# A fused adaLN, linear-attention and ternary-FFN block on eight cores: the same calls in a new order on every engine and in the load queue

## The chip, the cores and the metric

The kernel runs on all eight cores of one Trainium2 chip. Every core runs the same program on its own 512 tokens and sends nothing to the others. The metric is device time in microseconds (us) of the slowest core; less is better. A core has TensorE (PE, matmul), VectorE (DVE), ScalarE (ACT) and GpSimd (POOL), each of which takes its instructions strictly in the order written, and SyncE (SP), which here issues every transfer from and to memory. Semaphores are the only ties between engines.

## The reference, cut to what matters

```python
mod = (silu(c) @ wmod).reshape(2, 6, 1, 256)       # sa, ca, ga, sb, cb, gb
ga = sign(ga) * maximum(abs(ga), 0.25)             # the same for gb
h = layernorm(x) * (1 + ca) + sa                   # x: (2, 2048, 256)
q, k, v, g = h @ Wq.T + bq, h @ Wk.T + bk, h @ Wv.T + bv, sigmoid(h @ Wg.T + bg)
q, k = elu(rope(q)) + 1, elu(rope(k)) + 1          # 16 heads of 16
for chunk in chunks_of_64:                         # state over the whole sequence
    S += k_c.T @ v_c;  Z += k_c.sum()
    out_c = g_c * (q_c @ S) / (q_c @ Z + 1e-6)
x = x + ga * (out @ Wo.T + bo)
h = layernorm(x) * (1 + cb) + sb
w = clip(round(W / mean(abs(W))), -1, 1) * mean(abs(W))   # up, gate and down weights
x = x + gb * ((silu(h @ wu.T) * (h @ wg.T)) @ wd.T)
```

## The kernel before

A core owns 512 of the 2,048 tokens of one batch row, as two groups of 256 tokens (numbers 6 and 7). The linear attention also needs the summed state of all tokens ahead of its own, so each core computes the keys of up to six prefix groups (0 to 5) again, with zeroed rows where nothing lies ahead. The groups are taken in the sequence `ORDER = (0, 1, 2, 6, 3, 4, 5, 7)`. A group number below is a place in that sequence where a call has `k` for its argument (`turn_rows`, `normalise`, `modulate_first`, `norm_low`, `norm_high`, `tile_stats`).

Products are made with each operand split into a high and a low f16 part, so a projection of one group is 12 matmuls of 256 columns and two for the bias.

**First stage, per group.** `tile_stats` and `mean_var` (DVE), `norm_factors` (POOL), `normalise` (ACT), `turn_rows` (PE, transposes), `modulate_first` (ACT, L540), `norm_high` (DVE, L716) and `norm_low` (POOL, L364) make the normalised, modulated and split rows.

**Second stage, ten units.** A unit `u` is one group's keys, or, for the two own groups, its queries: units 0, 1, 2 are the keys of groups 0, 1, 2; units 3 and 4 are group 6 (k, q); 5, 6, 7 are the keys of groups 3, 4, 5; 8 and 9 are group 7 (k, q). Each goes through `project_unit` (PE), `rotate` (DVE, L731 and L733), `add_rope` (POOL, L358), for units 0 to 4 `cut_above` (DVE, L740), `exp` (ACT) and `elu_one` (DVE, L753). There are two buffers, so `rotate(u)` waits for `elu_one(u - 2)`. `sum_prefix(g)` (PE, L1215) adds a prefix group's outer product to a sum in PSUM; the sixth closes the stage.

**Weights on the side.** `gate_row` (PE, L1127), `gate_magnitudes` (ACT) and `gate_signs` (DVE) make the gates from `wmod`; `output_weights` (POOL, L381) multiplies `w_out` by them. `sum_abs` (ACT), `mean_magnitudes` (PE, L1135) and `scales` (DVE) give the ternary scales; then each half of an FFN weight goes through `clip` (DVE, L849), `excess` (POOL, L400) and `ternary` (ACT, L517), or through `compare` (DVE, L856 and L858).

**Attention and FFN.** `prefix_sums`, `prefix_state`, `numerator`, `gate_num`, `divide`, `turn_output`, `attention_high`, `attention_low`, `project_output`, `residual`, `inverse_std`, `normalise_second`, `turn_norm` and `modulate` follow for each own group, then `up_gate` (PE, L1348 and L1349), `silu`, `silu_gate`, `split_hidden` and `down` (PE). The first `up_gate` needs the up and gate weights in ternary form, of which `ternary(3)` is the last.

No planner works at run time: the order is five lists of calls, one for each engine, written by hand in the five engine blocks, the loads of SP among them. An instruction that waits holds up everything behind it in its list.

## Time and profile before

| | |
|---|---|
| median of 3 runs (lowest, highest) | 116.77 us (116.36, 116.97) |
| span of the profiled execution, slowest core (5) | 115.2 us |
| that median less this span | 1.57 us |
| spans of the eight cores | 110.3 to 115.2 us |
| PE, DVE, POOL, ACT busy | 91.0, 79.5, 68.6, 59.6 us |
| read from memory | 8.74 MB, all of it within the first 37 us |

The span runs from the first to the last instruction of one core. The profile gives no separate time for its own execution; what lies around the span is taken as the 1.57 us by which the median of the runs shown exceeds it. No engine is busy all the time, so a busy share alone doesn't say what bounds the kernel; the waits and their places do.

### The profile page before, as it was taken

How to read it: one execution, taken by the hardware profiler on the slowest of the kernel's cores; microseconds unless marked ns; L12 is line 12 of the kernel's file. 1: busy time of each engine (PE TensorE's matmuls, PEld its weight loads, DVE VectorE, ACT ScalarE, POOL GpSimd, SP SyncE). 2: the span in 40 equal slices, each digit the busy share in tenths (PEclk: the TensorE clock that was granted, in tenths of full speed). 3: DMA queues.
4: the chain of work that ended last, by engine and by line, in shares of the span. 5: the costliest groups of instructions: out<-in, count | busy, mean ns of one | idle time of the engine just before them, and what ended most of it. 6: DMA issues, size and time to landing. Idle time of an engine off the chain costs nothing.

```text
span 115.2 us, 2109 instructions; the slowest of 8 cores (110.3 to 115.2 us)
## 1 busy us (share of the span) xinstructions
PE 91.0 (79%) x780; PEld 74.4 (65%) x780; DVE 79.5 (69%) x182; ACT 59.6 (52%) x106; POOL 68.6 (60%) x74
## 2 busy tenths in 40 slices
PE   0029949999899399949999998296739899999980
PEld 0029926666798278837888876274537787888860
DVE  0400993969989998494499892877798897932632
ACT  4007404769984947940815472069517347946400
POOL 7030004648799289071399899699647652798540
PEclk9999999999999967995999999958985999999999
DMA  3899999999961000000000000000000000000023
GB/s 73 114 298 297 153 284 349 314 282 324 301 213 43 3 0 0 6 0 0 0 0 0 6 3 0 6 0 0 0 0 0 9 0 0 0 6 0 0 71 111
DMA packets 5246, 9.40 MB, mean 82 GB/s; under 512 B 370, under 2 KB 2802, under 8 KB 5236
## 3 DMA queue, kind: packets, MB, share of 16 engines
q1 hardware_dynamic: 5236, 9.27, 27.8%
q8 instruction: 6, 0.10, 0.3%
q14 instruction: 4, 0.03, 0.1%
HBM read 8.74 MB, written 0.52 MB: 80 GB/s over the span
## 4 chain that ended last, share of the span: by engine, by line
PE 44%; DVE 21%; ACT 10%; issue 8%; POOL 7%; DMA 5%; SPq 1%; ACTq 0%; DVEq 0%; POOLq 0%
PE bank L1215 6%; PE bank L1348 6%; DMA wmod<-in_w_mod_a 5%; PE bank L1349 5%; PE bank L1140 4%; PE bank L1105 3%; PE bank L1367 3%; PE bank L1369 3%; DVE k_pre L753 3%; POOL rot L358 3%; ACT o L540 3%; DVE neg L740 2%; PE bank L1170 2%; POOL state L375 2%; PE bank L1174 2%
## 5 line engine op out<-in xcount | busy, mean ns | idle before, releaser
L358 POOL TENSOR_TENSOR rot<-rot,neg 128x512 f32<-128x512 f32 x10 | 15.0, 1499 | 6.7 <-DVE neg L733 6.7
L1170 PE MATMUL bank<-wa_hi,n_hi 128*128 128x256 f16 x56 | 16.6, 296 | 2.0 <-DVE n_lo L719 1.6
L1174 PE MATMUL bank<-wa_hi,n_lo 128*128 128x256 f16 x56 | 16.8, 300 | 0.0
L1172 PE MATMUL bank<-wa_lo,n_hi 128*128 128x256 f16 x56 | 16.7, 298 | 0.0
L348 POOL TENSOR_TENSOR rstd<-var_s,minus_half 128x4 f32<-128x4 f32 (+1 forms) x5 | 6.0, 1200 | 15.2 <-DVE var_s L711 15.2
L1348 PE MATMUL bank<-n_hi,w 128*128 128x256 f16 x64 | 14.3, 273 | 0.6 <-DVE n_lo L935 0.6
L1349 PE MATMUL bank<-n_lo,w 128*128 128x256 f16 x64 | 14.2, 272 | 0.0
L1215 PE MATMUL bank<-k_pre,n 128*128 128x256 f32 x48 | 13.4, 430 | 0.2 <-DVE k_pre L753 0.2
L364 POOL TENSOR_TENSOR n_lo<-o,n_hi 128x512 f16<-128x512 f32 x7 | 9.1, 1297 | 7.2 <-DVE n_hi L716 7.2
L400 POOL TENSOR_TENSOR wf<-wf,x_sb 128x1024 f32<-128x1024 f32 x4 | 10.0, 2494 | 3.2 <-DVE x_sb L849 3.2
L410 POOL TENSOR_TENSOR hid_lo<-n 128x512 f16<-128x512 f32 x7 | 9.1, 1323 | 4.6 <-ACT n L612 4.6
L1105 PE MATMUL bank<-silu_c,wmod 128*128 128x1 f32 x32 | 5.4, 299 | 7.9 <-DMA wmod<-in_w_mod_a 7.9
L1215 PEld LDWEIGHTS bank<-k_pre,n 128*128 128x128 f32 x48 | 9.9, 217 | 2.0 <-DVE k_pre L753 0.6
L1105 PEld LDWEIGHTS bank<-silu_c,wmod 128*128 128x128 f32 x32 | 5.4, 261 | 7.9 <-DMA wmod<-in_w_mod_a 7.9
L942 DVE SCALAR_TENSOR_TENSOR n<-n,bank 128x512 f32<-128x512 f32 x8 | 5.5, 685 | 5.1 <-PE bank L1349 3.4
L731 DVE TENSOR_TENSOR rot<-bank,rope 128x512 f32<-128x512 f32 x10 | 6.9, 688 | 3.0 <-PE bank L1178 2.2
L581 ACT ACTIVATE n<-x_sb,offset,rstd 128x256 f32<-128x256 f32 x16 | 8.6, 592 | 0.5 <-POOL offset L352 0.5
L607 ACT ACTIVATE n<-bank,silu_scale 128x512 f32<-128x512 f32 x8 | 5.5, 684 | 5.8 <-PE bank L1349 4.9
L1140 PE MATMUL bank<-small,n 128*128 128x128 f32 x32 | 6.7, 341 | 2.1 <-ACT n L581 2.1
L1170 PEld LDWEIGHTS bank<-wa_hi,n_hi 128*128 128x128 f16 x56 | 5.9, 105 | 3.5 <-DVE n_lo L719 1.9
L1140 PEld LDWEIGHTS bank<-small,n 128*128 128x128 f32 x32 | 4.9, 180 | 4.5 <-issue 2.5
L702 DVE BATCH_NORM_STATS2 stats<-x_sb 128x6 f32<-128x256 f32 x16 | 5.7, 414 | 2.7 <-DMA x_sb<-in_x 2.6
(144 smaller groups left out, 236.4 us busy)
## 6 DMA issues: line engine op xcount, KB each, us to landing
x_sb<-in_x SPq DMA_DIRECT2D x8, 256.0 KB, 11.8
wmod<-in_w_mod_b SPq DMA_DIRECT2D x1, 1024.0 KB, 14.1
wf<-in_w_up SPq DMA_DIRECT2D x1, 1024.0 KB, 15.5
wf<-in_w_gate SPq DMA_DIRECT2D x1, 1024.0 KB, 17.1
wf<-in_w_down SPq DMA_DIRECT2D x1, 1024.0 KB, 19.1
wa<-in_w_vqg SPq DMA_DIRECT2D x1, 768.0 KB, 13.0
wmod<-in_w_mod_a SPq DMA_DIRECT2D x1, 512.0 KB, 6.2
wa<-in_w_k SPq DMA_DIRECT2D x1, 256.0 KB, 7.2
```

The source lines that it names most:

```text
L358: nc.gpsimd.tensor_tensor(pairs(rot[:, u % 2]), pairs(rot[:, u % 2]), pairs(neg[:, u % 2])[:, :, ::-1], ALU.add)\
L364: nc.gpsimd.tensor_tensor(n1_lo[:, ORDER[k]], h32[:, k % 2], n1_hi[:, ORDER[k]], ALU.subtract).then_inc(n1_lo_made, 1)
L400: nc.gpsimd.tensor_tensor(wf_cut[n], wf_cut[n], clipped[:, m % 3], ALU.subtract).then_inc(excess_made, 1)
L410: nc.gpsimd.tensor_tensor(hid_lo[:, i, 2 * p:2 * p + 2], hid[:, p], hid_hi[:, i, 2 * p:2 * p + 2], ALU.subtract)\
L1105: last = nc.tensor.matmul(dst[:, c, n:n + 1], wmod[:, kk, col:col + P], silu_c[:, kk:kk + 1], start=kk == 0, stop=kk == DC - 1)
L1140: last = nc.tensor.transpose(dst[:, c], src[:, c * P:(c + 1) * P], ident)
L1170: nc.tensor.matmul(dst[:, s], n1_hi[:, g, c, toks], wa_hi[:, c, cols], start=s == 0 and c == 0, stop=False, skip_group_check=True)
L1172: nc.tensor.matmul(dst[:, s], n1_hi[:, g, c, toks], wa_lo[:, c, cols], start=False, stop=False, skip_group_check=True)
L1174: nc.tensor.matmul(dst[:, s], n1_lo[:, g, c, toks], wa_hi[:, c, cols], start=False, stop=False, skip_group_check=True)
L1215: last = nc.tensor.matmul(ps_m[:, c], n1[:, TILES * g + s, c * P:(c + 1) * P], k_pre[:, n % 2, s], start=n == 0 and s == 0 and c == 0, sto ...
L1348: nc.tensor.matmul(dst[:, e], w[:, c, ee], h2_hi[:, i, c], start=c == 0, stop=False)
L1349: last = nc.tensor.matmul(dst[:, e], w[:, c, ee], h2_lo[:, i, c], start=False, stop=c == DC - 1)
```

## The change

Nothing is added, removed or resized: each engine makes the same calls with the same arguments and waits, and SP issues the same 19 input loads. Only the sequences differ. Lines of the changed file stand three further down than before (L716 becomes L719). The core of the diff:

```diff
             chunked = lambda w: w.rearrange("(c p) n -> p c n", p=P)
+            load_x(ORDER[0])
             sp.dma_start(small[:], small_t).then_inc(s_small, 16)
-            load_x(ORDER[0])
             sp.dma_start(wmod[:, :, 0:2 * D], chunked(w_mod_a)).then_inc(s_wmod_a, 16)
-            sp.dma_start(wa32[:, :, K], chunked(w_k)).then_inc(s_wk, 16)
-            sp.wait_ge(ba_zeroed, 1)
-            sp.dma_start(ba[::BIAS_ROWS // 2], b_attn.broadcast_to([2, 4 * D])).then_inc(s_ba, 16)
             load_x(ORDER[1])
             load_x(ORDER[2])
+            load_biases()
+            sp.dma_start(wa32[:, :, K], chunked(w_k)).then_inc(s_wk, 16)
+            load_x(ORDER[3])
+            load_x(ORDER[4])
+            sp.dma_start(wa32[:, :, D:4 * D], chunked(w_vqg)).then_inc(s_wvqg, 16)
             sp.dma_start(rope[:], rope_t).then_inc(s_rope, 16)
...
             sp.dma_start(wmod[:, :, 2 * D:6 * D], chunked(w_mod_b)).then_inc(s_wmod_b, 16)
+            sp.dma_start(wo32[:], chunked(w_out)).then_inc(s_wo, 16)
+            sp.dma_start(bo_rows[:], b_out.broadcast_to([P, D])).then_inc(s_wo, 16)
...
 # GpSimd
             norm_low(3)
+            norm_low(4)
+            add_rope(1)
+            output_weights()
             add_rope(2)
...
             add_rope(6)
-            output_weights()
+            add_rope(7)
             add_state(0, 0)
             add_state(0, 1)
             add_state(0, 2)
-            add_rope(7)
+            add_state(0, 3)
             add_rope(8)
...
 # ScalarE
             normalise(4)
+            weights_high()
             modulate_first(3)
             exp(0)
+            modulate_first(4)
+            normalise(5)
+            value_bias()
+            gate_magnitudes()
...
 # VectorE
+            value_weights()
             rotate(5)
-            output_bias()
             cut_above(4)
             add_abs()
-            norm_high(6)
+            second_columns()
             scales()
             elu_one(4)
+            clip(1)
             norm_high(7)
-            clip(1)
             rotate(6)
             elu_one(5)
+            rotate(7)
+            output_bias()
             mask_state(0, 0)
             mask_state(0, 1)
-            rotate(7)
-            value_weights()
             elu_one(6)
             rotate(8)
-            clip(2)
             elu_one(7)
             rotate(9)
+            clip(2)
+            mask_prefix()
             elu_one(8)
...
 # TensorE
             keep_busy(6)
+            turn_rows(1)
+            turn_rows(2)
             project_unit(0, "k")
             sum_value_bias()
-            turn_rows(1)
-            turn_rows(2)
-            gate_row()
+            project_unit(1, "k")
             turn_rows(3)
-            project_unit(1, "k")
             turn_rows(4)
             project_unit(2, "k")
+            gate_row()
...
             mean_magnitudes()
+            turn_rows(7)
+            sum_kv(0)
             sum_prefix(2)
...
             prefix_state()
+            project_values(1)
             numerator(0)
             sum_kv(1)
+            project_gate(1)
             turn_output(0, 0)
-            project_gate(1)
             turn_output(0, 1)
...
             up_gate(1, 1)
+            up_gate(1, 2)
+            up_gate(1, 3)
             down(0, 0)
```

The first of three places is VectorE in the middle of the second stage, from the last call of `scales` on. Before, L753 is `elu_one(4)`, L716 `norm_high(7)`, L849 `clip(1)`, and L731 with L733 `rotate(6)`:

```order
L840 TENSOR_TENSOR prod3<-prod3,scale3 128x1
L753 SCALAR_TENSOR_TENSOR q_own<-rot,neg 128x512
L716 CAST n1_hi<-o 128x512
L849 TENSOR_SCALAR x_sb<-wf32,thr 128x1024
L731 TENSOR_TENSOR rot<-bank5,rope 128x512
L733 TENSOR_TENSOR neg<-bank5,rope 128x512
L753 SCALAR_TENSOR_TENSOR k_pre<-rot,neg 128x512
L868 TENSOR_TENSOR kv_m<-bank7,mask 128x272
```

The same place in the changed kernel:

```order
L843 TENSOR_TENSOR prod3<-prod3,scale3 128x1
L756 SCALAR_TENSOR_TENSOR q_own<-rot,neg 128x512
L852 TENSOR_SCALAR x_sb<-wf32,thr 128x1024
L719 CAST n1_hi<-o 128x512
L734 TENSOR_TENSOR rot<-bank5,rope 128x512
L736 TENSOR_TENSOR neg<-bank5,rope 128x512
L756 SCALAR_TENSOR_TENSOR k_pre<-rot,neg 128x512
L734 TENSOR_TENSOR rot<-bank1,rope 128x512
```

The last `norm_high` and the first `clip` changed places, and the rotation of unit 7 follows that of unit 6 without the two masks of the attention state (L868) between them.

The second place is TensorE early on, from the end of `project_unit(0)`. Before, L1114 and L1117 are `sum_value_bias`, L1140 x8 is `turn_rows(1)` and `(2)`, L1127 `gate_row`, the next L1140 `turn_rows(3)`:

```order
L1178 MATMUL bank<-bias_a,pick 128x256 x2
L1114 MATMUL bank<-ba,s_n_row 128x256
L1117 MATMUL bank<-wa,sa_rows 128x256 x2
L1140 MATMUL bank<-small,n 128x128 x8
L1127 MATMUL bank<-wmod,silu_rows 128x512 x2
L1140 MATMUL bank<-small,n 128x128 x4
L1170 MATMUL bank<-wa_hi,n_hi 128x256
```

In the changed kernel the same place reads:

```order
L1181 MATMUL bank<-bias_a,pick 128x256 x2
L1117 MATMUL bank<-ba,s_n_row 128x256
L1120 MATMUL bank<-wa,sa_rows 128x256 x2
L1173 MATMUL bank<-wa_hi,n_hi 128x256
L1175 MATMUL bank<-wa_lo,n_hi 128x256
L1177 MATMUL bank<-wa_hi,n_lo 128x256
L1173 MATMUL bank<-wa_hi,n_hi 128x256
```

The second projection now follows the value bias at once; its transposes moved ahead of the first projection, and the gate row behind the third.

The third place is GpSimd late in the second stage. Before, the first L358 is `add_rope(6)`, L381 `output_weights`, L375 `add_state`, L358 x2 `add_rope(7)` and `(8)`, L387 `output_split`:

```order
L358 TENSOR_TENSOR rot<-rot,neg 128x512
L381 TENSOR_TENSOR wo_scaled<-wo,gates 128x512
L375 TENSOR_TENSOR state<-state,kv_m 128x136 x3
L358 TENSOR_TENSOR rot<-rot,neg 128x512 x2
L375 TENSOR_TENSOR state<-state,kv_m 128x136
L387 TENSOR_TENSOR wo_lo<-wo_scaled,wo_hi 128x512
L393 TENSOR_TENSOR x_sb<-x_sb,bo_gated 128x512
```

In the changed kernel (L390 is `output_split`, L361 x2 `add_rope(6)` and `(7)`, L378 `add_state`, L403 `excess(1)`):

```order
L390 TENSOR_TENSOR wo_lo<-wo_scaled,wo_hi 128x512
L361 TENSOR_TENSOR rot<-rot,neg 128x512 x2
L378 TENSOR_TENSOR state<-state,kv_m 128x136 x4
L361 TENSOR_TENSOR rot<-rot,neg 128x512 x2
L403 TENSOR_TENSOR wf<-wf,x_sb 128x1024
L396 TENSOR_TENSOR x_sb<-x_sb,bo_gated 128x512
L378 TENSOR_TENSOR state<-state,kv_m 128x136
```

The rope addition of unit 7 follows that of unit 6 at once, ahead of all state additions, and `output_weights` has moved up to before `add_rope(2)`.

## Rows read from the trace of the kernel before

**Rows 1.** The page: span.
```profile
span 115.2 us, 2109 instructions; the slowest of 8 cores (110.3 to 115.2 us)
```

**Rows 2.** VectorE in order of time: start, us, instruction, [idle before <-releaser].
```profile
28.25 0.41 DVE L740 TENSOR_SCALAR neg<-rot 128x512 f32<-128x512 f32 x1
...
47.63 0.69 DVE L731 TENSOR_TENSOR rot<-bank,rope 128x512 f32<-128x512 f32 x1 [1.89 <-PE bank L1178]
...
49.17 1.49 DVE L740 TENSOR_SCALAR neg<-rot 128x512 f32<-128x512 f32 x1
...
56.20 0.43 DVE L716 CAST n_hi<-o 128x512 f16<-128x512 f32 x1 [2.91 <-ACT o L540]
...
57.27 0.68 DVE L731 TENSOR_TENSOR rot<-bank,rope 128x512 f32<-128x512 f32 x1
...
61.57 1.27 DVE L802 SCALAR_TENSOR_TENSOR wv_sum<-wa,cv_scale,wv_bias 128x256 f32<-128x256 f32 x2
```

**Rows 3.** TensorE in order of time, 40 to 78.
```profile
40.30 0.84 PE L1140 MATMUL bank<-small,n 128*128 128x128 f32 x4 [1.85 <-ACT n L581]
...
51.02 3.28 PE L1215 MATMUL bank<-k_pre,n 128*128 128x256 f32 x8
...
74.70 0.44 PE L1140 MATMUL bank<-small,o 128*128 128x128 f32 x2 [2.13 <-DVE o L893]
...
77.53 0.64 PE L1140 MATMUL bank<-small,o 128*128 128x128 f32 x2
```

**Rows 4.** Stretch: busy us (instructions) of PE, PEld, DVE, ACT, POOL; PEclk, DMA share, GB/s.
```profile
52.00:56.00 4.00, 4.00 (x20) 3.28 (x19) 1.26 (x6) 0.85 (x2) 0.28 (x1) 0.63 0.00 0
```

**Rows 5.** The closing chain: ACT, DVE, POOL and PE in order of time.
```profile
69.60 0.60 ACT L574 ACTIVATE m_sum<-bank 128x512 f32<-128x512 f32 x1 [1.25 <-PE bank L1215]
...
85.22 0.81 DVE L849 TENSOR_SCALAR x_sb<-wf,thr 128x1024 f32<-128x1024 f32 x1
...
86.11 2.46 POOL L400 TENSOR_TENSOR wf<-wf,x_sb 128x1024 f32<-128x1024 f32 x1 [1.46 <-DVE x_sb L849]
...
88.59 1.06 ACT L517 ACTIVATE w<-wf 128x1024 f16<-128x1024 f32 x1 [0.45 <-POOL wf L400]
...
89.86 0.27 PE L1348 MATMUL bank<-n_hi,w 128*128 128x256 f16 x1 [0.43 <-DVE n_lo L935]
```

**Rows 6.** TensorE in order of time, 16 to 33.
```profile
16.81 0.39 PE L1170 MATMUL bank<-wa_hi,n_hi 128*128 128x256 f16 x1 [1.65 <-DVE n_lo L719]
...
19.91 1.22 PE L1114 MATMUL bank<-ba,s_n_row 1*128 1x256 f32 x2
...
22.92 1.68 PE L1140 MATMUL bank<-small,n 128*128 128x128 f32 x8
24.44 1.88 PE L1127 MATMUL bank<-wmod,silu_rows 128*128 128x512 f32 x4
...
29.73 0.28 PE L1170 MATMUL bank<-wa_hi,n_hi 128*128 128x256 f16 x1 [0.35 <-POOL n_lo L364]
...
31.27 1.84 PE L1105 MATMUL bank<-silu_c,wmod 128*128 128x1 f32 x16
```

**Rows 7.** Groups by line and shape: busy us, mean ns of one, idle before.
```profile
L358 POOL TENSOR_TENSOR rot<-rot,neg 128x512 f32<-128x512 f32 x10 | 15.0, 1499 | 6.7 <-DVE neg L733 6.7
L753 DVE SCALAR_TENSOR_TENSOR k_pre<-rot,neg 128x512 f32<-128x512 f32 x6 | 6.1, 1014 | 0.4 <-ACT neg L552 0.4
```

**Rows 8.** SP's queue in order of time: the issue of the key weights.
```profile
2.11 0.47 SPq L297 DMA_DIRECT2D wa<-in_w_k  x1
```

**Rows 9.** DMA: rate in the 40 slices; KB and us to landing of the key weights.
```profile
GB/s 73 114 298 297 153 284 349 314 282 324 301 213 43 3 0 0 6 0 0 0 0 0 6 3 0 6 0 0 0 0 0 9 0 0 0 6 0 0 71 111
...
wa<-in_w_k SPq DMA_DIRECT2D x1, 256.0 KB, 7.2
```

**Rows 10.** GpSimd in order of time, 60 to 63.
```profile
60.24 1.26 POOL L381 TENSOR_TENSOR wo_scaled<-wo,gates 128x512 f32<-128x512 f32 x1
61.48 1.69 POOL L375 TENSOR_TENSOR state<-state,kv_m 128x136 f32<-128x136 f32 x3
```

More of the change, by code:

```diff
@@ L441, in _ @@
             add_state(0, 2)
-            add_rope(7)
+            add_state(0, 3)
             add_rope(8)
-            add_state(0, 3)
-            output_split()
+            add_rope(9)
+            excess(1)
             bias_residual(0)
-            excess(1)
             add_state(1, 0)
+            excess(2)
             add_state(1, 1)
-            add_rope(9)
             add_state(1, 2)
             add_state(1, 3)
-            excess(2)
             inverse_std(0, 0)
@@ L457, in _ @@
             excess(3)
-            excess(5)
             inverse_std(1, 0)
@@ L462, in _ @@
             split_hidden(0, 1)
+            excess(5)
             split_hidden(0, 2)
@@ L658, in _ @@
             exp(7)
+            gate_tanh(0)
+            prefix_sums()
+            exp(8)
             values(1)
-            output_high()
-            exp(8)
-            prefix_sums()
+            exp(9)
             attention_high(0, 0)
-            exp(9)
-            load_silu()
-            gate_tanh(1)
             attention_high(0, 1)
             ternary(1)
+            gate_tanh(1)
             queries(1)
+            load_silu()
             ternary(2)
@@ L977, in _ @@
             key_weights_low()
-            bias_low()
-            tile_stats(1)
-            tile_stats(2)
+            tile_stats(3)
             norm_high(0)
-            mean_var(1)
-            tile_stats(3)
+            spread_condition()
             tile_stats(4)
             mean_var(2)
-            weights_low(0)
+            bias_low()
+            norm_high(1)
+            norm_high(2)
             rotate(0)
-            weights_low(1)
-            norm_high(1)
             tile_stats(5)
@@ L991, in _ @@
             tile_stats(6)
-            tile_stats(7)
-            mean_var(3)
-            norm_high(2)
-            cut_above(0)
-            rotate(1)
-            norm_high(3)
-            elu_one(0)
-            rotate(2)
-            norm_high(4)
-            second_columns()
-            cut_above(1)
+            mean_var(3)
+            weights_low(0)
+            cut_above(0)
+            weights_low(1)
+            elu_one(0)
+            norm_high(3)
+            norm_high(4)
+            rotate(1)
@@ L1003, in _ @@
+            rotate(2)
+            gate_signs()
+            cut_above(1)
+            elu_one(1)
+            rotate(3)
+            cut_above(2)
+            tile_stats(7)
             mean_var(4)
-            elu_one(1)
-            cut_above(2)
-            rotate(3)
             elu_one(2)
+            cut_above(3)
+            norm_high(5)
+            norm_high(6)
             rotate(4)
-            norm_high(5)
-            cut_above(3)
-            gate_signs()
             elu_one(3)
+            value_weights()
@@ L1422, in _ @@
             turn_output(1, 0)
+            turn_output(1, 1)
             turn_norm(0, 0)
-            turn_output(1, 1)
             turn_norm(0, 1)
@@ L1429, in _ @@
             up_gate(0, 1)
-            up_gate(0, 2)
             turn_norm(1, 0)
             turn_norm(1, 1)
+            up_gate(0, 2)
             up_gate(0, 3)
@@ L1435, in _ @@
             up_gate(1, 1)
+            up_gate(1, 2)
+            up_gate(1, 3)
             down(0, 0)
-            up_gate(1, 2)
             down(0, 1)
-            up_gate(1, 3)
             down(0, 2)
```

114 lines of the change are left out of this document (52 added, 62 removed).

## The prediction, made before the changed kernel ran

> **What bounds the kernel now.** I first read the chain of waits, then each engine in order of time, then the stretches. No engine is the bound throughout: the core falls into stages, and the time is set where the chain passes from one to the next. So I follow three moments. The first is the start of a unit's `rotate` on VectorE. The second, T, is the end of the last `sum_prefix`, when ScalarE may copy the sum: 69.60 [rows 5]. The third, U, is the first `up_gate` at 89.86 [rows 5]. From U to the end the changed kernel has the same matmuls to do, and they leave TensorE almost no room.
>
> Up to T, ten units pass through VectorE, and VectorE stands still twice over work whose place in a list was bad [rows 2]. Before `rotate(5)`, at 47.63, it waited 1.89 for a projection. TensorE was late with that one, since it had itself waited 1.85 at 40.30 for normalised rows [rows 3]. Before 56.20 it waited 2.91 in `norm_high(7)`, with `clip(1)` and `rotate(6)` ready behind it. The rows for it come out of `turn_rows(7)`, which TensorE put behind a `sum_prefix` that took 3.28 [rows 3]; the granted clock of that stretch is 0.63, a mean of the lower level (1.2 GHz) and the full one (2.4 GHz) [rows 4]. So from `rotate(5)` to `rotate(6)`, 47.63 to 57.27, 9.64 us pass.
>
> From T to U 20.26 us pass, and the last four steps are serial: `clip(3)` starts at 85.22, then come `excess(3)` with 2.46, `ternary(3)` with 1.06, and `up_gate` [rows 5]. U is 4.64 after the start of that clip, and the normalised rows of the FFN arrive at nearly the same time.
>
> **The change, part by part.** No instruction is added or dropped, so each term is a wait that goes or comes.
>
> *Start to `rotate(0)`: no gain.* The key weights landed at 2.11 + 7.2 = 9.3 [rows 8, 9]. They are now behind two more loads of x and the biases, 520 KB. At the 298 and 153 GB/s of the slices there [rows 9] that is 1.7 to 3.4 us, so 11.0 to 12.7. The first projection starts at 16.81 [rows 6] and needs them with two short conversions in between; at either bound they hide behind the modulation, whose own load has not moved. The transposes of places 1 and 2 now come ahead of this projection, in time that TensorE otherwise spends on filler or idle. I leave 16.81 as it is; bounds: 1.5 earlier, 1.5 later.
>
> *Third key projection: 2.5 earlier.* It started at 29.73 [rows 6]. After the value bias, at 22.92, stood eight transposes (1.68) and the gate row (1.88). In the new order the second projection follows at 22.92. At the lower level a projection takes 19.91 - 16.81 = 3.1, and at the full one 31.27 - 29.73 = 1.54 [rows 6]. With 1.68 for the transposes of places 3 and 4, the third starts at 27.7 if the level stays low, at 25.3 if it rises at once. I take 27.2, near the first, since the level rose only at about 27 before. The gate row follows it, and its consumers (`gate_signs`, and behind that `output_weights` on GpSimd) come later than the row did: VectorE runs `gate_signs` after `rotate(2)` now, and `add_rope(2)` is queued behind `output_weights`, 1.26 [rows 10]. That 1.26 falls in the time in which VectorE has unit 1 to finish; if it didn't, `rotate(4)` would be 1.3 later.
>
> *To `rotate(5)`: 2.3 earlier, 45.3.* The 2.5 of lead and the 1.89 of idle time go; `value_weights`, two instructions of 1.27 [rows 2] with a smaller one of 0.6 ahead of them, now stands before `rotate(5)`, which is 1.9 later for it. 2.5 + 1.9 - 1.9 = 2.5, of which I take 2.3. Bounds: 0 (the lead is lost on ScalarE's longer list) and 4.
>
> *To `rotate(6)`: 3.6 more, 51.3.* Of the 9.64, the wait of 2.91 goes: `norm_high(7)` stands behind `elu_one(4)` and `clip(1)`, which ran after or beside that wait, and `turn_rows(7)` ahead of `sum_prefix(2)`. `norm_high(6)` and `output_bias`, 0.4 each, leave the interval, and the column scales, 0.2, come in. 9.64 - 2.91 - 0.84 + 0.2 = 6.1, rounded with a shorter wait for `mean_magnitudes` to 6.0. Bounds: 1.0 (the wait stays, only the 0.8 moves) and 4.5.
>
> *To T: 1.6 more, T = 62.1.* From `rotate(6)` to T it was 69.60 - 57.27 = 12.33. `value_weights` (1.9) and `clip(2)` (0.8) leave the interval on VectorE, and on GpSimd `output_weights` and three state additions, 1.26 + 1.69 [rows 10], no longer stand between `add_rope(6)` and `add_rope(7)`. Only part of that counts, since TensorE is next: from 27.2 it has ten projections of 1.54, six prefix sums of about 1.8 (half of 3.28 is 1.64, and the others of the trace are near 1.9) and some 5.6 of smaller work (1.84 of it the second `mod_columns` [rows 6]), together 31.8. That ends at 59.0 without a single wait, so I take 62.1, with 3 us of waits. Bounds: 60 and 66.
>
> *T to U: 0.9 less, 19.4.* `project_values(1)` now stands ahead of `numerator(0)`: +1.54. In return `project_gate(1)` no longer lies between the two `turn_output` of group 6, which started at 74.70 and 77.53 [rows 3]; one transposition is 0.44, so 2.4 goes. The two changes lie on the same chain: 1.54 - 2.4 = -0.9. Bounds: -3 (the table load of `load_silu`, moved behind `attention_high(0, 1)`, counts too) and +1.5 (`excess(2)`, like `excess(3)` 2.46, stands now between the first and second state addition of group 7, and the wait for it ends last).
>
> *U to the end: none.* 115.2 - 89.86 = 25.3 [rows 1, 5]. `down(0, 0)` and its fellows go behind all `up_gate`, with their total on TensorE unchanged; `ternary(5)` goes later and is needed only by the first `down`, which goes later too.
>
> **Sum.** T 69.6 - 2.3 - 3.6 - 1.6 = 62.1; U 62.1 + 19.4 = 81.5; end 81.5 + 25.3 = 106.8. Against 115.2 that is 8.4 less. The median of the runs shown is 1.57 above the profiled span; with that kept, the time is **108.4 us**.
>
> **A rule that speaks against it.** VectorE's `cut_above`, which reads and writes SBUF, takes 0.41 where GpSimd rests and 1.49 where an addition runs on GpSimd [rows 2]; `elu_one`, with two inputs in SBUF, has a mean of 1.01 [rows 7], and a product of `rotate` of the same size, which reads PSUM, takes 0.69 [rows 2]. The Trainium skill states this (SBUF — State Buffer, Who interferes with whom): VectorE in a two-port mode, or with two inputs in SBUF, and GpSimd share a pair of ports as an exclusive lock, and the one that issues second blocks until the first is done. The trace agrees, with those numbers. By that rule a denser schedule meets the lock more often, which the first rival takes up.
>
> **The rivals.**
> 1. *The freed time turns into waits between VectorE and GpSimd.* Between the third projection and T stand 18 such VectorE instructions (four `cut_above`, seven `elu_one` and, of the same kind, seven `norm_high`), beside GpSimd's additions of 1.5 each [rows 7]. Before, one of them lost about 0.3 on the average (1.01 less 0.69). If they lose half an addition, 0.75, T is 18 x 0.45 = 8 later at most, and about half of that once TensorE's own 3 us of waits are taken off: +4, **112.4**. For it: GpSimd has as much to do in 8 us less. Against it: VectorE's idle times, not the locked ones, are the longest in the list of waits.
> 2. *Better than that:* the lead of early TensorE and the shorter T to U both come in at their bounds, 1.5 and 2 more: **104.5**.
> 3. *Slower, through the clock.* TensorE has 31.8 us of work between 27.2 and 62.1 at the full level and 3 us of room, so it is nearly the bound itself. If its new order brings more idle times like the 1.85 of before, after which it ran some 4 us at the lower level [rows 3, 4], every microsecond of work in such a stretch takes two. With a share f of the 31.8 at the lower level and no other wait, TensorE reaches T at 59.0 + 31.8 f. From f = 1/3 on, T is back at 69.6 and the kernel no faster; at f = 0.45, T is 73.3 and the time 73.3 + 19.4 + 25.3 + 1.6 = **119.6**. Against it: the new order has fewer idle times on TensorE.
> 4. *No change:* U is held by `clip(3)`, `excess(3)` and `ternary(3)`, and these wait for something that has not moved. Nothing in the trace is of that kind but the weights' loads, which land within 37 us. **116.8**.
>
> **How the numbers follow.** Forecast (105 to 111): 0.59. Rival 1 (111 to 115): 0.18. Rival 2 (below 105): 0.07. Rival 4: 0.05. Rival 3: 0.11. The likeliest gives 108.4. The range 104.0 to 113.5 holds the forecast, most of rivals 1 and 2, and leaves out about 0.2. A measurement of this kernel tells some 0.5% from no change. Faster by more than that are the forecast and rivals 1 and 2, 0.84; within it 0.05; slower 0.11.
>
> **What would show it.** In the profile of the changed kernel: the third key projection at about 27; no wait before the last `norm_high`; `rotate(6)` at about 51 and the copy of the prefix sum at about 62; `up_gate` at about 81.5, right behind `ternary(3)`; 25.3 from there to the end. Wrong would be a `rotate(6)` later than 54 with VectorE busy throughout (rival 1), a granted clock under 0.8 over most of 27 to 62 (rival 3), or a span from T to U above 21 with GpSimd's `excess(2)` as what ends last.

## The result, and the profile after

The changed kernel takes **107.38 us** (median of five runs). One of the five, of 147.92, ran with a lower granted clock on all cores and is left out of the ratio, as a few longer runs of other kernels are; the other four lie between 106.41 and 107.69. Against the kernel before this is a ratio of **0.928, 95% interval 0.919 to 0.938**. The forecast was 108.4, faster.

The span falls from 115.2 [rows 1] to 105.5:

```profile
span 105.5 us, 2109 instructions; the slowest of 8 cores (101.6 to 105.5 us)
```

TensorE of that core in order of time (start, us, instruction, idle before and its releaser). L1173 is the projections, L1181 their bias, L1117 and L1120 the value bias, L1130 the gate row, L1138 `mean_magnitudes`, L1218 `sum_prefix`:

```profile
16.15 0.28 PE L1173 MATMUL bank<-wa_hi,n_hi 128*128 128x256 f16 x1 [0.18 <-DVE n_lo L722]
...
18.88 0.39 PE L1181 MATMUL bank<-bias_a,pick 128*128 128x256 f16 x2 [1.25 <-DVE bias_a L794]
19.20 0.69 PE L1117 MATMUL bank<-ba,s_n_row 1*128 1x256 f32 x2
19.83 1.13 PE L1120 MATMUL bank<-wa,sa_rows 128*128 128x256 f32 x4
...
25.36 1.88 PE L1130 MATMUL bank<-wmod,silu_rows 128*128 128x512 f32 x4
...
44.59 0.35 PE L1138 MATMUL bank<-scale,mean_mat 128*128 128x3 f32 x2 [1.46 <-DVE sb_shift L820]
...
46.00 3.55 PE L1218 MATMUL bank<-k_pre,n 128*128 128x256 f32 x8
```

The first projection starts only 0.7 earlier than in [rows 6], but TensorE had been idle for 0.18 ahead of it, not 1.65. The value bias, which was 1.22 for its first line there, is 0.69. And the `sum_prefix` behind `mean_magnitudes` takes 3.55, as the same call took 3.28 in [rows 3].

VectorE, the rows that answer to [rows 2]: the starts of `rotate(5)`, `(6)` and `(7)` (L734), and `mask_prefix` (L876):

```profile
41.10 0.68 DVE L734 TENSOR_TENSOR rot<-bank,rope 128x512 f32<-128x512 f32 x1
...
47.30 0.68 DVE L734 TENSOR_TENSOR rot<-bank,rope 128x512 f32<-128x512 f32 x1
...
51.68 0.69 DVE L734 TENSOR_TENSOR rot<-bank,rope 128x512 f32<-128x512 f32 x1 [2.50 <-PE bank L1181]
...
61.46 0.30 DVE L876 TENSOR_TENSOR pre_state<-bank,mask 128x136 f32<-128x136 f32 x1 [2.00 <-PE bank L1261]
```

The waits of 1.89 and 2.91 that the kernel before had are gone. A new one of 2.50 stands before `rotate(7)`, and it ends with TensorE: 46.00 + 3.55 puts the sum's end at about 49.5, and the projection behind it comes late.

The stretches of TensorE there (columns as in [rows 4]) show its granted clock in the eighth column: 0.78 and 0.79, means of the full level and the lower one:

```profile
44.00:48.00 4.00, 3.41 (x43) 2.85 (x44) 3.39 (x15) 2.80 (x5) 0.54 (x1) 0.78 0.00 0
48.00:52.00 4.00, 4.00 (x27) 3.34 (x26) 1.50 (x3) 0.55 (x1) 3.42 (x3) 0.79 0.00 0
```

The closing chain, as in [rows 5]: T on ScalarE, `excess(3)` on GpSimd, `ternary(3)` on ScalarE, U on TensorE:

```profile
60.03 0.60 ACT L577 ACTIVATE m_sum<-bank 128x512 f32<-128x512 f32 x1 [3.78 <-PE bank L1218]
...
76.07 2.45 POOL L403 TENSOR_TENSOR wf<-wf,x_sb 128x1024 f32<-128x1024 f32 x1 [1.74 <-DVE x_sb L852]
...
78.55 1.06 ACT L520 ACTIVATE w<-wf 128x1024 f16<-128x1024 f32 x1 [0.45 <-POOL wf L403]
...
79.81 0.37 PE L1351 MATMUL bank<-n_hi,w 128*128 128x256 f16 x1 [0.20 <-issue]
```

T is 60.03 and U 79.81.

**One core is not the program.** The slowest core of a profile differs from the others in the clock that it was granted and in its waits, so I read the same points on all eight cores of each profile. The table gives medians over the eight: the first start, the third key projection, then the lengths of the steps between `rotate` starts (r0, r2, r5, r6), T and U, and U itself; times of runs in the last column.

| kernel | first | third | first-r0 | r0-r2 | r2-r5 | r5-r6 | r6-T | T-U | U | time |
|---|---|---|---|---|---|---|---|---|---|---|
| before | 16.69 | 29.28 | 3.47 | 11.50 | 13.17 | 9.64 | 12.33 | 20.25 | 87.47 | 116.77 |
| changed | 16.17 | 23.30 | 2.88 | 8.68 | 12.91 | 6.21 | 11.04 | 19.79 | 78.22 | 107.38 |
| e1, loads undone | 18.36 | 27.62 | 3.39 | 9.16 | 15.51 | 6.21 | 11.85 | 19.79 | 84.55 | 114.19 |
| e2, TensorE front undone | 15.71 | 26.71 | 8.21 | 7.66 | 13.04 | 6.20 | 11.04 | 19.78 | 82.02 | 112.17 |
| e9, loads alone | 17.24 | 33.16 | 3.09 | 15.71 | 13.08 | 8.50 | 12.34 | 21.08 | 93.66 | 124.80 |
| e3, middle undone | 16.32 | 23.39 | 2.88 | 8.67 | 12.91 | 8.28 | 11.21 | 19.79 | 79.97 | 109.54 |
| e8, middle alone | 16.99 | 28.84 | 3.21 | 11.18 | 13.16 | 6.64 | 13.15 | 22.22 | 87.81 | 117.79 |
| e10, e8 and `excess(2)` | 16.74 | 28.11 | 3.44 | 10.06 | 13.16 | 6.64 | 13.16 | 22.79 | 86.80 | 116.54 |
| e4, sum ahead | 16.48 | 23.11 | 2.38 | 8.67 | 12.90 | 6.23 | 10.38 | 20.12 | 77.10 | 107.22 |
| e5, front filled | 16.40 | 22.82 | 2.10 | 8.85 | 12.91 | 6.20 | 11.24 | 19.79 | 77.73 | 107.09 |
| e7, e4 and e5 | 17.13 | 23.38 | 1.86 | 8.59 | 12.92 | 6.22 | 10.38 | 20.12 | 77.31 | 106.33 |
| e6, tail filled | 16.40 | 23.30 | 2.63 | 8.66 | 12.91 | 6.20 | 11.04 | 21.71 | 79.56 | 109.99 |
| e11, `clip(3)` ahead | 17.32 | 23.48 | 1.86 | 8.66 | 12.91 | 6.22 | 10.37 | 22.07 | 79.47 | 108.14 |
| e12, `excess(3)` held | 16.84 | 22.89 | 1.85 | 8.66 | 12.90 | 6.23 | 10.38 | 21.48 | 78.24 | 107.62 |

From before to changed, the medians say where the 9.2 us by which U is earlier came from: 1.1 up to the first `rotate`, 2.8 from there to `rotate(2)`, 0.3, 3.4 to `rotate(6)`, 1.3 to T, and 0.5 to U.

### The profile page after: what moved, and what is told of

The parts are those of the page before. It is cut to its first block, busy times and chain, and to the rows that moved or that the text cites. A ratio compares the mean times of both kernels' runs of the same rounds, so it can differ in the third digit from the quotient of the medians.

```text
span 105.5 us, 2109 instructions; the slowest of 8 cores (101.6 to 105.5 us)
## 1 busy us (share of the span) xinstructions
PE 85.4 (81%) x780; PEld 71.1 (67%) x780; DVE 76.7 (73%) x182; ACT 60.0 (57%) x106; POOL 67.0 (64%) x74
## 4 chain that ended last, share of the span: by engine, by line
PE 39%; DVE 31%; DMA 10%; POOL 7%; issue 5%; ACT 3%; SPq 3%; DVEq 0%; ACTq 0%
DMA x_sb<-in_x 10%; PE bank L1218 8%; PE bank L1351 5%; PE bank L1352 5%; DVE stats L705 3%; PE bank L1370 3%; PE bank L1372 3%; DVE neg L743 2%; DVE rot L734 2%; POOL n_lo L367 2%; DVE neg L736 2%; DVE k_pre L756 2%; PE bank L1143 2%; DVE n_hi L719 2%; PE bank L1173 2%
## 5 line engine op out<-in xcount | busy, mean ns | idle before, releaser
L1173 PE MATMUL bank<-wa_hi,n_hi 128*128 128x256 f16 x56 | 15.3, 273 | 0.8 <-POOL n_lo L367 0.5
L1177 PE MATMUL bank<-wa_hi,n_lo 128*128 128x256 f16 x56 | 15.3, 272 | 0.0
L1175 PE MATMUL bank<-wa_lo,n_hi 128*128 128x256 f16 x56 | 15.3, 272 | 0.0
L361 POOL TENSOR_TENSOR rot<-rot,neg 128x512 f32<-128x512 f32 x10 | 13.7, 1383 | 2.0 <-DVE neg L736 2.0
L351 POOL TENSOR_TENSOR rstd<-var_s,minus_half 128x4 f32<-128x4 f32 (+1 forms) x5 | 6.6, 1322 | 11.7 <-DVE var_s L714 11.6
L1218 PE MATMUL bank<-k_pre,n 128*128 128x256 f32 x48 | 12.7, 420 | 0.0
L413 POOL TENSOR_TENSOR hid_lo<-n 128x512 f16<-128x512 f32 x7 | 8.3, 1217 | 6.2 <-ACT n L615 6.2
L367 POOL TENSOR_TENSOR n_lo<-o,n_hi 128x512 f16<-128x512 f32 x7 | 8.2, 1191 | 5.2 <-DVE n_hi L719 5.2
L1218 PEld LDWEIGHTS bank<-k_pre,n 128*128 128x128 f32 x48 | 9.7, 208 | 1.5
L403 POOL TENSOR_TENSOR wf<-wf,x_sb 128x1024 f32<-128x1024 f32 x4 | 9.5, 2385 | 1.7 <-DVE x_sb L852 1.7
L705 DVE BATCH_NORM_STATS2 stats<-x_sb 128x6 f32<-128x256 f32 x16 | 5.9, 415 | 5.3 <-DMA x_sb<-in_x 5.3
L734 DVE TENSOR_TENSOR rot<-bank,rope 128x512 f32<-128x512 f32 x10 | 6.9, 686 | 2.8 <-PE bank L1181 2.5
L1351 PEld LDWEIGHTS bank<-n_hi,w 128*128 128x128 f16 x64 | 6.3, 98 | 1.9 <-DVE n_lo L938 0.6
L1173 PEld LDWEIGHTS bank<-wa_hi,n_hi 128*128 128x128 f16 x56 | 5.5, 99 | 2.5 <-POOL n_lo L367 0.9
L1372 PE MATMUL bank<-w,hid_lo 128*128 128x256 f16 x32 | 7.0, 273 | 0.0
```

Of the source, the lines that this page charges most:

```text
L361: nc.gpsimd.tensor_tensor(pairs(rot[:, u % 2]), pairs(rot[:, u % 2]), pairs(neg[:, u % 2])[:, :, ::-1], ALU.add)\
L367: nc.gpsimd.tensor_tensor(n1_lo[:, ORDER[k]], h32[:, k % 2], n1_hi[:, ORDER[k]], ALU.subtract).then_inc(n1_lo_made, 1)
L403: nc.gpsimd.tensor_tensor(wf_cut[n], wf_cut[n], clipped[:, m % 3], ALU.subtract).then_inc(excess_made, 1)
L705: nc.vector.bn_stats(stats[:, TILES * k + s], x_sb[:, TILES * g + s]).then_inc(ln_stats, 1)
L1173: nc.tensor.matmul(dst[:, s], n1_hi[:, g, c, toks], wa_hi[:, c, cols], start=s == 0 and c == 0, stop=False, skip_group_check=True)
L1175: nc.tensor.matmul(dst[:, s], n1_hi[:, g, c, toks], wa_lo[:, c, cols], start=False, stop=False, skip_group_check=True)
```

## The experiments

e2, e3, e8 and e9 ran together (the kernel before took 115.8 there), then e4, e5, e6 and e10 (116.1), then e1, e7 and e11 (116.7), and e12 alone (120.5). The last two groups ran on other chips, so a difference of 1 us between groups settles nothing.

### Where the early lead comes from: e2, e9, e1

**e2** is the changed kernel with the old front of TensorE's list:

```diff
-            turn_rows(1)
-            turn_rows(2)
             project_unit(0, "k")
             sum_value_bias()
-            project_unit(1, "k")
+            turn_rows(1)
+            turn_rows(2)
+            gate_row()
             turn_rows(3)
+            project_unit(1, "k")
             turn_rows(4)
             project_unit(2, "k")
-            gate_row()
```

> The changed kernel with TensorE's old front: first projection, value bias, transposes of places 1 and 2, gate row, then the second projection. All other lists stay new. Theory A (most of the lead at rotate(5), 41.1 against 47.6, comes from TensorE's new front, which starts its projections 0.2 us after the transposes and runs them in steps of 0.11 us): TensorE has idle time again before the first projection, its steps are 0.21 us until about 26, the third projection starts at about 28 instead of 23.8, rotate(5) at 43.5 to 45.5, time 109.5 to 112. Theory L (the new order of loads and of VectorE's list gave the lead): third projection at 25 at most, time 107 to 108.5.

Measured: 112.17 (111.91 to 112.32), 4.8 above the changed kernel, just above the range of Theory A. VectorE shows why (its slowest core, in order of time; L719 is `norm_high(1)`, L734 `rotate(0)`):

```profile
25.30 0.43 DVE L719 CAST n_hi<-o 128x512 f16<-128x512 f32 x1 [5.76 <-ACT o L543]
...
27.16 0.68 DVE L734 TENSOR_TENSOR rot<-bank,rope 128x512 f32<-128x512 f32 x1
```

The new list of VectorE runs `norm_high(1)` and `(2)` ahead of `rotate(0)`. With the transposes behind the value bias again, their rows are 5.76 late, and everything is queued behind that. So undoing TensorE's new front costs 4.8 with the other lists new; the lists of the two engines hang together.

**e9** is the kernel before with the new order of its 21 loads alone (the load part of the diff of the change):

> The kernel before with nothing changed but the order of loads, which is the new one. Theory A: the first projection stays at 16.5 to 17, rotate(5) within 1 us of 47.6, time 116 to 117.5. Theory L: first projection 1 us earlier or its steps at 0.11 us, rotate(5) at 45 or less, time 112 to 114.5.

Measured: 124.80, ratio 1.062 (1.051 to 1.073): **slower**, which neither expectation allowed. On VectorE of its slowest core (this L705 is the first instruction of `tile_stats(7)`):

```profile
28.94 0.75 DVE L705 BATCH_NORM_STATS2 stats<-x_sb 128x6 f32<-128x256 f32 x2 [4.43 <-DMA x_sb<-in_x]
```

The new order loads the x of the last place behind `w_up` and the mask. The old list of VectorE asks for it before `rotate(1)`, the new one after `cut_above(2)`, 7.7 us later (34.66 against 27.00 for `rotate(1)` in the changed kernel's profile). Of the 6.2 by which U is later than in the kernel before, 4.2 lie in this step (r0-r2).

**e1** is the reverse: the changed kernel with the load order of before.

> The changed kernel with the load order of before. In that order the x of the fifth place (tile_stats(4)) has 1,024 KB more ahead of it, 3.4 us at the 300 GB/s of the slices there. Theory (the new loads are a part of the early lead): tile_stats(4), which now runs at 16.2, waits for x until about 19.6, bias_low and rotate(0) behind it go 3 us later, and the time is 109.5 to 110.5. Rival (VectorE had slack there, the order of the engines alone gives the lead): rotate(1) within 1 us of the changed kernel's, 107 to 108.

Measured: 114.19 median (112.65 to 115.24), ratio 0.984 (0.977 to 0.991): some 6.5 above the changed kernel, over twice what the theory said, and far from the rival. The table has the start 2.2 later (its `tile_stats(1)` and `(2)` get their x behind the key weights again) and, as expected, `tile_stats(4)` waits, until 19.11 on the slowest core. A second loss of 2.6 lies between `rotate(2)` and `rotate(5)`, and was not in the expectation. VectorE and GpSimd of that core, in order of time (lines as in the kernel before: L381 is `output_weights`, L358 `add_rope(2)` and `(3)`, L740 `cut_above(2)`):

```profile
19.11 0.75 DVE L702 BATCH_NORM_STATS2 stats<-x_sb 128x6 f32<-128x256 f32 x2 [1.25 <-DMA x_sb<-in_x]
...
36.93 1.27 POOL L381 TENSOR_TENSOR wo_scaled<-wo,gates 128x512 f32<-128x512 f32 x1 [3.01 <-DMA bo_rows<-in_b_out]
38.16 2.49 POOL L358 TENSOR_TENSOR rot<-rot,neg 128x512 f32<-128x512 f32 x2
...
39.46 1.48 DVE L740 TENSOR_SCALAR neg<-rot 128x512 f32<-128x512 f32 x1 [1.86 <-POOL rot L358]
```

`output_weights` moved up in GpSimd's list, and the output weights and their bias are the last loads of the old order. GpSimd waits 3.01 for them with `add_rope(2)` behind. So loads and lists are one change: the lists alone keep 1.6% of the 7.2%, and the loads alone make the kernel slower.

### The middle: e3 and e8

**e3** is the changed kernel with two moves of the middle undone, `norm_high(7)` on VectorE and `turn_rows(7)` with `sum_kv(0)` on TensorE; **e8** makes such moves in the kernel before. For e3:

```diff
+            norm_high(7)
             clip(1)
-            norm_high(7)
...
+            sum_prefix(2)
             turn_rows(7)
             sum_kv(0)
-            sum_prefix(2)
```

> The changed kernel with norm_high(7) back ahead of clip(1) and turn_rows(7) and sum_kv(0) back behind sum_prefix(2). Theory of the prediction (the wait of VectorE in norm_high(7) was worth 3.6 us of the time): rotate(6) at 50.3 to 51.5 instead of 47.3, time 109.5 to 111. Rival P (from here to T the bound is TensorE, and the wait only moved: rotate(7) waited 2.5 us for its projection): rotate(6) as late as that, but the sixth sum_prefix ends within 1 us of 60.0 and the time is 107 to 108.5.

Measured: 109.54, ratio 0.942 (0.934 to 0.951), 2.2 above the changed kernel, as the theory said. r5-r6 is 8.28 in place of 6.21 on the median core, T to U unchanged, so the 2.07 stay in the time. The wait that returns on VectorE is 1.98, before `norm_high(7)`, on every core (here the slowest):

```profile
50.09 0.43 DVE L719 CAST n_hi<-o 128x512 f16<-128x512 f32 x1 [1.98 <-ACT o L543]
```

For e8, `norm_high(7)` behind `clip(1)` and `turn_rows(7)` ahead of `sum_prefix(2)` in the kernel before:

> The kernel before with only these two moves: norm_high(7) behind clip(1) on VectorE, turn_rows(7) ahead of sum_prefix(2) on TensorE. Theory of the prediction: no wait in norm_high(7), rotate(6) at 54 instead of 57.3, time 113 to 114.5. Rival P: rotate(6) at 54, the wait comes back at rotate(7) or later, time 115.5 to 117.

Measured: 117.79 (115.37 to 118.75): no gain. r5-r6 falls from 9.64 to 6.64 and T comes 1.6 earlier, but T to U grows from 20.25 to 22.22 on the median core (23.6 on the slowest), and U is where it was.

**e10** tested one cause. On three cores of e8, its slowest among them, `elu_one(9)` met `excess(2)` on GpSimd and took 2.83, where it takes 0.95 on the other five:

```profile
74.22 3.32 POOL L400 TENSOR_TENSOR wf<-wf,x_sb 128x1024 f32<-128x1024 f32 x1
75.26 2.83 DVE L753 SCALAR_TENSOR_TENSOR q_own<-rot,neg 128x512 f32<-128x512 f32 x1
```

It moves `excess(2)` behind that:

```diff
-            excess(2)
...
             bias_residual(1)
+            excess(2)
```

> The kernel before with the two moves of the middle (norm_high(7) behind clip(1), turn_rows(7) ahead of sum_prefix(2)) and excess(2) moved behind bias_residual(1) on GpSimd. With the two moves alone, T came 3.3 us earlier and up_gate did not, and elu_one(9) took 2.83 us beside excess(2). Theory E (the lock between the two engines gave the gain back): elu_one(9) takes 0.7 to 1.0, up_gate at 87.5 to 88.5 instead of 90.0, time 113 to 114.5. Rival (something else holds this stretch, such as the queries of group 7): up_gate within 0.7 us of 90, time 115 to 116.5.

Measured: 116.54 (115.35 to 118.22), no gain that can be told. `elu_one(9)` takes 0.95 again on every core, and T to U is still 22.79. That does not clear the meeting, since the edit only moved it: on each core one of the two products of the division of group 7 (L893) now takes 1.09 to 2.55, where both together take 0.69 in the kernel before. On core 1:

```profile
79.89 2.55 POOL L400 TENSOR_TENSOR wf<-wf,x_sb 128x1024 f32<-128x1024 f32 x1
79.90 2.83 DVE L893 TENSOR_TENSOR o<-gated,rden 128x256 f32<-128x256 f32 x2
```

The trace of the kernel before shows a second cause. Its cores 0 and 3 reached T 5.3 and 5.7 us ahead of its slowest core, yet needed 22.2 and 22.4 from T to U where the other six needed 20.25. Core 0 and core 1 reached T at 64.28 and 64.33, and U at 86.49 and 84.58. Their stretches (columns as in [rows 4]), first core 0:

```profile
74.00:78.00 4.00, 2.32 (x12) 1.61 (x12) 2.92 (x10) 2.08 (x5) 2.62 (x3) 0.56 0.00 0
78.00:82.00 4.00, 2.09 (x65) 1.89 (x65) 1.95 (x10) 0.88 (x1) 1.76 (x2) 0.50 0.00 0
```

Then core 1:

```profile
74.00:78.00 4.00, 2.28 (x74) 1.99 (x74) 2.96 (x10) 3.01 (x5) 3.06 (x3) 1.00 0.00 0
78.00:82.00 4.00, 2.09 (x21) 1.82 (x14) 3.26 (x11) 0.73 (x2) 2.54 (x3) 0.76 0.00 0
```

The same list takes 1.9 longer where the lower level (0.50) covers 74 to 82. The 24 cores of the kernel before, e8 and e9, which have the same lists behind T, agree: on twelve the granted clock is 0.50 from 12 to 20 us behind T (seven of them in e8), and they need 21.97 to 23.64; the other twelve need at most 21.16. Among the twelve at 0.50, the four with the long `elu_one(9)` are those that need 23.6. So what e8 had left of its gain at T, 1.6, went to the lower level, about 2 us on seven of its cores, and on three of them another 1.4 to 1.7 went to the meeting. Why the level falls there was not shown, since no run here holds the clock. In the changed kernel T to U is 19.79 on each of its eight cores.

### Two small waits: e4, e5, e7

**e4** puts `sum_prefix(2)` ahead of `mean_magnitudes`, so that TensorE works where it waited 1.46; **e5** takes `bias_low` and `norm_high(0)` ahead of `tile_stats(3)`, whose x is late (`spread_condition`, which the expectation of e7 names, stays behind it). The edit of e4, then that of e5:

```diff
+            sum_prefix(2)
             mean_magnitudes()
             turn_rows(7)
             sum_kv(0)
-            sum_prefix(2)
```

```diff
             key_weights_low()
+            bias_low()
+            norm_high(0)
             tile_stats(3)
-            norm_high(0)
             spread_condition()
             tile_stats(4)
             mean_var(2)
-            bias_low()
```

> The changed kernel with sum_prefix(2) moved ahead of mean_magnitudes on TensorE, into the 1.46 us that TensorE waited there. Theory C (that wait costs twice, as idle time and through the lower clock after it, where the next sum_prefix took 3.55 us instead of 1.9): the wait is gone, the matmuls stay at the full level from 44 to 52, the projection that rotate(7) waits for is about 3 us earlier, the copy of the prefix sum at 57 to 58.5 instead of 60.0, time 105 to 106. Rival D (VectorE bounds the stretch anyway): the copy at 59.5 to 60.5, time 107 to 108.

> The changed kernel with bias_low and norm_high(0) ahead of tile_stats(3) on VectorE, so that neither waits for the fourth load of x. Theory: the first projection no longer waits 1.25 us for its bias, rotate(0) at 18.1 instead of 19.5, rotate(5) at 40, time 106 to 107. Rival: norm_factors(2), normalise(3) and the lists behind it depend on the load anyway, rotate(5) stays within 0.5 of 41.1 and the time is 107 to 108.

Measured: 107.22 (ratio 0.929, 0.920 to 0.937) and 107.09 (105.57 to 107.97), neither of which can be told from the changed kernel's 107.38. Yet each did its step: r6-T is 10.38 to 10.39 on all eight cores with e4, where the changed kernel has 11.04 on seven and 12.73 on the slowest; first-r0 falls from 2.88 to 2.10 with e5. With e4 the two sums run together on TensorE, 3.62 on seven cores, and on the slowest 4.13 (granted clock 0.81 from 44 to 46), in place of 1.89 and 3.55 on the slowest core of the changed kernel:

```profile
42.88 4.13 PE L1218 MATMUL bank<-k_pre,n 128*128 128x256 f32 x16
```

The time is the slowest core's, and with either edit alone some core still met the other's loss. The front has one of its own. On the four slowest cores of the changed kernel (1, 3, 4 and 7) TensorE waits 1.25 for the bias of the first projection, and behind it the granted clock falls on three of them, to 0.60 to 0.70 from 20 to 24. On core 1 (columns as in [rows 4]):

```profile
20.00:24.00 4.00, 3.71 (x17) 2.40 (x17) 3.93 (x12) 3.54 (x6) 3.81 (x6) 0.60 0.92 235
```

With e5 the second projection runs at the full step of 0.11 on all eight cores. **e7** has both edits:

> The changed kernel with both sum_prefix(2) ahead of mean_magnitudes on TensorE and bias_low, spread_condition ahead of tile_stats(3) on VectorE. Theory (each of the two gave its gain on its own stretch, but the slowest core was held by the other one): on all eight cores rotate(0) follows the first projection within 2.7, rotate(6) to T is 10.4 where some cores had 12.7, the slowest core ends 1 to 1.5 earlier, and the time is 106.0 (105.2 to 106.5). Rival (the start of the first projection, or VectorE, sets the slowest core anyway): 107.2, as each gave alone.

Measured: **106.33** (105.94 to 106.86, six runs), ratio 0.923 (0.915 to 0.930), the fastest kernel of the study. r6-T is 10.38 and first-r0 1.86 on the median core. The interval still overlaps that of the changed kernel, so the 1.0 may be real and is not settled. On two cores, the slowest among them, first-r0 is 2.95 and 3.11, above the 2.7 that was expected: there the matmuls of the first projection are 0.21 apart, as on six cores of the kernel before.

### Filling VectorE's last wait: e6, e11, e12

VectorE waits 2.00 before `mask_prefix`. **e6** puts `compare(0)` there, and `excess(2)` ahead of the first state addition of group 7:

```diff
 # GpSimd
             bias_residual(0)
+            excess(2)
             add_state(1, 0)
-            excess(2)
...
 # VectorE
             clip(2)
+            compare(0)
             mask_prefix()
...
             residual(0, 1)
-            compare(0)
```

> The changed kernel with compare(0) moved into VectorE's 2 us wait before mask_prefix, and excess(2) ahead of the first state addition of group 7 on GpSimd. Theory: from the copy of the prefix sum to the first up_gate 17.8 to 18.3 instead of 19.8, time 105.5 to 106. Rival: one of the two only moves a wait (numerator(1) becomes later than VectorE, or elu_one(9) stands behind excess(2) in the shared port), 19.3 or more, time 107 to 108.

Measured: 109.99, ratio 0.947 (0.933 to 0.960), 2.6 above the changed kernel, more than even the rival said; T to U 21.71 in place of 19.79. First the changed kernel's VectorE, on core 5, where `compare(0)` (L859, L861) runs late, and what follows it (L896 the division of group 7, L922 `normalise_second`):

```profile
67.61 0.82 DVE L859 TENSOR_SCALAR w<-wf,thr 128x1024 f16<-128x1024 f32 x1
68.46 1.28 DVE L861 SCALAR_TENSOR_TENSOR w<-wf,thr,w 128x1024 f16<-128x1024 f32 x1
...
70.75 1.26 DVE L896 TENSOR_TENSOR o<-gated,rden 128x256 f32<-128x256 f32 x2
71.94 0.40 DVE L922 TENSOR_SCALAR k_pre<-x,mv,rstd 128x256 f32<-128x256 f32 x1
```

In e6, on core 1, VectorE and GpSimd in order of time (L361 `add_rope`, L403 `excess(1)`):

```profile
57.85 2.95 POOL L361 TENSOR_TENSOR rot<-rot,neg 128x512 f32<-128x512 f32 x2
...
59.59 1.76 DVE L859 TENSOR_SCALAR w<-wf,thr 128x1024 f16<-128x1024 f32 x1
60.76 2.80 POOL L403 TENSOR_TENSOR wf<-wf,x_sb 128x1024 f32<-128x1024 f32 x1
61.38 3.26 DVE L861 SCALAR_TENSOR_TENSOR w<-wf,thr,w 128x1024 f16<-128x1024 f32 x1
```

The pair takes 5.0 in place of 2.1, and each half ends 0.6 and 1.1 after the GpSimd instruction beside it ended (at 60.80 and 63.56): its own work seems to begin only then. What part of the 1.9 is due to this, and what to `excess(2)`, moved at the same time, no run separates.

**e11** takes e7 and puts `clip(3)`, 0.8 long, into that wait; so `clip(3)` also leaves the stretch behind T in which VectorE has no idle time:

```diff
             clip(2)
+            clip(3)
             mask_prefix()
...
             normalise_second(0, 0)
-            clip(3)
```

> As e7_front_and_sum, and clip(3) stands right behind clip(2), where VectorE waits for prefix_state, in place of behind normalise_second(0, 0), where it has no idle time. Theory (VectorE's list sets T to U): GpSimd's wait of 1.74 before excess(3) goes, T to U is 0.8 to 1.2 shorter, and the time 0.9 under e7_front_and_sum. Rival (VectorE and GpSimd block one another): as compare(0) did at the same place, where it took 5.0 in place of 2.1, clip(3) takes 2 us or more beside add_rope and excess(1), the state mask goes later by that, and T to U is as long as in e7_front_and_sum or up to 1 longer.

Measured: 108.14 (107.26 to 108.70), ratio 0.938 (0.929 to 0.946), T to U 22.07 in place of e7's 20.12: slower, and by more than either mechanism as written. `clip(3)` was lengthened (with `clip(2)` 2.50 for two in place of 1.6), and the wait hid that in part: the first product of the division of group 7 starts 14.43 behind T on the median core, in e7 13.98. That 0.45 is the rival's part. The rest is another meeting. With its input early, GpSimd's `excess(3)` no longer waited 1.74 and moved onto the division (VectorE and GpSimd of core 0):

```profile
72.41 3.40 DVE L896 TENSOR_TENSOR o<-gated,rden 128x256 f32<-128x256 f32 x2
...
73.01 2.52 POOL L403 TENSOR_TENSOR wf<-wf,x_sb 128x1024 f32<-128x1024 f32 x1
```

The two products took 3.40 in place of 1.26, and end at 75.81, 0.28 after `excess(3)`; they do so on all eight cores. **e12** holds `excess(3)` back until the division is done:

```diff
             bias_residual(1)
+            pool.wait_ge(o_made, 4)
             excess(3)
```

> As e11_clip_ahead, with one added wait: GpSimd starts excess(3) only when the division of group 7 (o_made at 4) is done. Theory (in e11_clip_ahead the two products o<-gated,rden took 3.40 in place of 1.26 because excess(3) had become early and ran beside them): they take 1.3 again, T to U falls from 22.2 to 19.2 (0.9 under e7_front_and_sum's 20.1, for clip(3) is out of VectorE's full stretch), and the time is 105.5 (104.8 to 106.2). Rival (the early clip(3) itself costs the time, with 1.7 in the stretch before the state mask): T to U stays above 21 and the time above 107.

Measured: 107.62 (106.72 to 108.09), T to U 21.48: by the numbers the rival, not the theory's 105.5 and 19.2. The products are 1.26 again, as the theory said, but the collision only moved on, to `normalise_second` (L923, and L897 for the products; VectorE's lines of this kernel stand one further down; core 1):

```profile
71.80 1.26 DVE L897 TENSOR_TENSOR o<-gated,rden 128x256 f32<-128x256 f32 x2
72.98 2.77 DVE L923 TENSOR_SCALAR k_pre<-x,mv,rstd 128x256 f32<-128x256 f32 x2
73.14 2.46 POOL L403 TENSOR_TENSOR wf<-wf,x_sb 128x1024 f32<-128x1024 f32 x1 [0.70 <-DVE o L897]
```

Two instructions of 0.40 took 2.77, on every core. The rival's own cause, the 0.45 that the early `clip(3)` costs ahead of the division, is there as in e11, but it is the smaller part. So nothing was won by taking away the idle 1.74 of GpSimd in the changed kernel, which had kept `excess(3)`, 76.07 to 78.52 there, beside instructions of VectorE that mostly read PSUM; only the last of these rows, a cast within SBUF, is longer beside it than elsewhere (0.29 in e11):

```profile
76.23 0.76 DVE L903 TENSOR_TENSOR o_lo<-bank,o_hi 128x256 f16<-128x256 f32 x2
77.09 0.55 DVE L929 TENSOR_SCALAR neg<-bank,cb_scale,sb_shift 128x256 f32<-128x256 f32 x1
77.67 0.99 DVE L931 CAST n_hi<-neg 128x256 f16<-128x256 f32 x1
```

## Why the prediction was right, and where its steps were not

The time, 107.38 for 108.4, is near, and the main mechanism held: waits over the place of a call left the lists, U came 10.05 earlier (89.86 to 79.81), and the end followed. Several steps did not hold, and the total is close in part by luck.

- **Start to `rotate(0)`, "no gain".** Wrong by 2.3 on the profiled core (21.84 to 19.53), 1.4 on the median core. I saw that the new loads could cost nothing, and did not ask what they bring: the x of places 1 to 4 come earlier. e1 has the first projection 2.2 and `rotate(0)` 2.9 later with the old loads.
- **Third key projection, 27.2.** It started at 23.83 (23.30 on the median core), ahead even of the bound of 25.3, which let TensorE's level rise only behind 22.92. The level was misread already in the rows before: it had not risen "only at about 27", for the gate row at 24.44 took 1.88 [rows 6], as it does at the full level in the changed kernel (25.36). There the first projection has matmuls 0.11 apart on all eight cores, where six cores before had 0.21, and the value bias is 1.8 long in place of 3.0. These are levels told by steps, since the profile's clock row reads 1.00 there in both kernels. TensorE now comes straight from the transposes, but that the level is up for this reason was not shown: core 1 of the kernel before has the step of 0.11 behind an idle time of 1.81.
- **To `rotate(5)`, 2.3 earlier.** The mis-sized term: 6.5 earlier (41.10), outside its own bound of 4. Both items above are in it. e2 prices TensorE's front at 4.8 and e1 the loads at some 6.5; they overlap, as each needs the other.
- **To `rotate(6)`, 3.6 more.** 47.63 to 57.27 was 9.64, and is 6.20: 3.44. Held; e3 shows 2.1 of it as the moves that it undoes. Part of the wait of 2.91 before was the lower level: on three of its cores, where that `sum_prefix` was not slowed, the wait was 1.23 and the step 7.96.
- **To T, 1.6 more.** On the profiled core the step failed: 12.73 in place of 12.33. The wait turned up on TensorE, 1.46 for `mean_magnitudes`, with a lower clock behind it and a `sum_prefix` of 3.55; the other seven cores have 11.04 (1.3 less) and a `sum_prefix` of 1.99 there. I had counted TensorE's waits as 3 us of room without placing them. e4 removes it.
- **T to U, 0.9 less.** 20.26 to 19.78, 0.5. Of the bounds, `excess(2)` was ready to cost time as said (TensorE waits 1.7 for the state), but VectorE is busy in that stretch and not held by it. U came right behind `ternary(3)`, as forecast.
- **U to the end.** 25.3 to 25.6: 0.3 more, where no change was forecast.

The total was near because errors partly cancelled: 4.2 too little in the front, against 0.2, 2.0 and 0.4 too much in the three terms behind it and 0.3 at the end, which leaves the 1.3 by which the span (105.5) is under the 106.8 of the sum.

**The rivals.** The first, waits between VectorE and GpSimd, did not take the gain, but it limits what more can be had: e6, e11 and e12 each filled or moved an idle time and made T to U longer. The Trainium skill (SBUF — State Buffer, Who interferes with whom) says that the later of the two engines blocks for the whole instruction of the other, if VectorE has two inputs in SBUF or runs in a two-port mode, and that one input in SBUF outside those modes does not contend. The runs agree: products with both inputs in SBUF, 3.40 for 1.26; a scaling from SBUF, 2.77 for 0.8; and L903, which has one input in PSUM, kept its 0.76 beside `excess(3)`. Whether the scaling ran in a two-port mode no run shows by itself. The second rival did not come: the early lead passed its bound, but T to U did not. The third, the clock, did not decide the sign, but e8 shows that a gain of 3.0 in the old lists can be given back where the lower level covers the serial part. Its working joined two places: the stretch of [rows 4], 52 to 56, does not follow the idle time of 1.85 at 40.30, behind which the granted clock was 0.50 only from about 41 to 45. The fourth fell.
